# Gathering the mixing matrices as quarter rows on 128 partitions, and x issued from ScalarE's queue

## The chip, the cores and the metric

One Trainium2 chip, one core. Times are device microseconds of that core. The profile is of one profiled execution; times quoted as medians are of unprofiled executions of the same kernel.

## What is computed

x is a batch of 32 blocks of 32 channels by 256. Each block has an index from 1 to 198 that picks one of 200 mixing matrices of 32x32 (`weights[conditions]`), and the channels are mixed with it:

```
w = weights[conditions]                      # (32, 32, 32)
y = einsum('bct,bcd->bdt', x, w)             # (32, 32, 256), 1024 tokens of 256
```

On the 1024 tokens y runs a mixture of experts: scores are `sigmoid(y @ gate_w.T)`, the two best of eight experts by score plus a bias are chosen for each token, each expert computes `silu(s*y @ w1.T) * (s*y @ w3.T) @ w2.T` with the token's score s, and a shared expert (sw1, sw2, sw3) computes the same without a score for all tokens. The result is x + the routed experts + the shared one.

## The kernel before

Tokens are laid out as 8 tiles of 128 (four blocks of 32 channels each), in two groups of 512 tokens. There are five engines with a program each, ordered by semaphores written out by hand; no planner.

The start goes like this. SyncE (SP) loads the 32 indices onto 32 partitions (L215), then the first half of x (L216). GpSimd (POOL) waits for the indices and gathers with one indirect DMA 32 rows of 4 KB, one matrix a partition (L257, `cond_rows`). When that instruction has been worked off, `gather_started` lets SP go on with the second half of x (L219), the gate (L220), the expert bias broadcast to 128 partitions (L221), the shared expert's weights (L222), the routed weights in two loads (L224) and the residual (L225). VectorE (DVE) clears `cond_diag` and `gate_split` (L383, L384), waits for the gather, and transposes (L386) in 32x32 blocks so that the channel c comes onto the partition:

```
dve.transpose(cond_turned[:], cond_rows[:].rearrange("b c d -> b d c"))
```

The result is on 32 partitions. Eight copies of 32x128 elements put it onto the diagonals of `cond_diag`, so that one 128x128 matrix a tile mixes four blocks: five of the copies on DVE (L390, L392), three on ScalarE (ACT, L326, L328). The first group's mix needs three of DVE's and one of ACT's.

TensorE (PE) runs 15 matmuls on zeros (L530) from the start. Then it mixes (L538): 2 groups x 2 halves of 256 x 4 tiles, each a float32 matmul of 128x128 that the trace shows as two, 32 in all, in the order (g, m). ACT works in program order: three diagonal copies, the gate's cast (L331), the casts of the shared weights (L305, L308), and then after each (g, m) the cast of the mixed x from PSUM (`xt_hi`, L339). DVE takes the low part (`xt_lo`, L401). PE goes on with eight gate passes (L548, the last of them put behind the first pass of the shared expert), the shared expert's products (L576), the routing's small matmuls and the rest. The scores go to DVE, which picks the experts; the chosen scores go to DRAM (L227) and come back broadcast (`scale`, L233) before the first routed expert can be scaled (L496). From there on PE works through the experts, and at the end results are copied out (L378, L524) and stored (L249).

Of the kernel before, what the change touches and what calls it, by code (L numbers as in the profile page):

```python
# [28 lines left out]
F32 = mybir.dt.float32  # L29
# [8 lines left out]
P = 128  # L38
# [3 lines left out]
TILES = TOKENS // P  # L42
PER_TILE = P // CH
GROUPS = 2
GT = TOKENS // GROUPS
# [4 lines left out]
W13 = 2 * W1  # L50
WCOLS = W13 + DIM
PAIRS = EXPERTS // 2
KEY_BASE = float(2 ** 23)
# [3 lines left out]

def adaln_ffn_kernel(nc, x, index, cond_w, bias, gate, weights, residual, scratch, out):
    with ExitStack() as ctx:
# [15 lines left out]
        gate_in = sb("gate_in", [P, KT, EXPERTS])  # L75

# [3 lines left out]
        score = sb("score", [P, TILES, EXPERTS])  # L80
        bias_sb = sb("bias_sb", [P, EXPERTS])
        w_in = sb("w_in", [P, EXPERTS + 1, WCOLS])
        residual_sb = sb("residual_sb", [P, KT, TOKENS])
# [50 lines left out]
        x_loaded = [sem(f"x_loaded{g}") for g in range(GROUPS)]  # L134
        gate_loaded = sem("gate_loaded")
        shared_loaded = sem("shared_loaded")
        routed_loaded = sem("routed_loaded")
# [68 lines left out]

        turned = cond_turned[:].rearrange("c d (i j) -> c i d j", j=PER_TILE)

        def diag_block(g, j):

            return cond_diag[j * CH:(j + 1) * CH, g * GTILES:(g + 1) * GTILES, j * CH:(j + 1) * CH]

        @block.sync
        def _(sp):
            sp.dma_start(index_sb[:], index).then_inc(index_loaded, 16)  # L215
            sp.dma_start(x_in[:, 0:GTILES, :], x[:, 0:GTILES, :]).then_inc(x_loaded[0], 16)  # L216

            sp.wait_ge(gather_started, 1)
            sp.dma_start(x_in[:, GTILES:TILES, :], x[:, GTILES:TILES, :]).then_inc(x_loaded[1], 16)  # L219
            sp.dma_start(gate_in[:], gate).then_inc(gate_loaded, 16)  # L220
            sp.dma_start(bias_sb[:], bias.partition_broadcast(P)).then_inc(gate_loaded, 16)  # L221
            sp.dma_start(w_in[:, 0, :], weights[:, 0, :]).then_inc(shared_loaded, 16)  # L222
            for e in (1, 1 + PAIRS):
                sp.dma_start(w_in[:, e:e + PAIRS, :], weights[:, e:e + PAIRS, :]).then_inc(routed_loaded, 16)  # L224
# [28 lines left out]
        @block.gpsimd  # L253
        def _(pool):

            pool.wait_ge(index_loaded, 16)
            pool.indirect_dma_start(  # L257
                out=cond_rows[:].rearrange("b c d -> b (c d)"), out_offset=None,
                in_=cond_w, in_offset=bass.IndirectOffsetOnAxis(ap=index_sb[:].bitcast(U32), axis=0),
                engine_sem=gather_started,  # L260
            ).then_inc(cond_gathered, 16)
            pool.memset(identity[:], 0.0).then_inc(constants_blank, 1)
            pool.memset(within[:], 1.0).then_inc(constants_blank, 1)
            pool.memset(eights[:], 8.0).then_inc(constants_ready, 1)
            pool.memset(order[:], 0).then_inc(constants_ready, 1)
            pool.iota(falling_i[:], pattern=[[-1, EXPERTS]], base=EXPERTS - 1,
                      channel_multiplier=0).then_inc(constants_ready, 1)
            pool.wait_ge(constants_blank, 2)
            pool.affine_select(out=identity[:], in_=identity[:], compare_op=ALU.not_equal, fill=1.0,
                               base=0, pattern=[[-1, P]], channel_multiplier=1).then_inc(constants_ready, 1)  # L270
            pool.memset(within[:, :, 0:1], 0.0).then_inc(constants_ready, 1)

            def w13_low(turn, slot, source):
                for which in range(2):
                    pool.wait_ge(w13_hi_ready, turn * 2 + which + 1)
                    part = slice(which * W1, (which + 1) * W1)
                    pool.tensor_tensor(w13_lo[slot][:, part], w_in[:, source, part], w13_hi[slot][:, part].bitcast(F32),  # L277
                                       ALU.subtract).then_inc(w13_lo_ready, 1)

            def w2_low(turn, slot, source):  # L280
                pool.wait_ge(w2_hi_ready, turn + 1)
                pool.tensor_tensor(w2_lo[slot][:], w_in[:, source, W13:WCOLS], w2_hi[slot][:].bitcast(F32),
                                   ALU.subtract).then_inc(w2_lo_ready, 1)

            def pair(turn):

                first, then, next_ = (expert_of(pool, turn + k) for k in range(3))
                w13_low(turn + 1, 0, bass.ds(then + 1, 1))
                w2_low(turn, 1, bass.ds(first + 1, 1))
                w13_low(turn + 2, 1, bass.ds(next_ + 1, 1))  # L290
                w2_low(turn + 1, 0, bass.ds(then + 1, 1))

            w13_low(0, 0, 0)
            w2_low(0, 0, 0)
            w13_low(1, 1, bass.ds(expert_of(pool, 1) + 1, 1))
            running = pairs_to_run(pool)
            pair(1)
            further_pairs(pool, running, lambda i: pair(i * 2 + 1))

        @block.scalar  # L300
        def _(act):
            def w13_high(slot, source):
                for which in range(2):
                    part = slice(which * W1, (which + 1) * W1)
                    act.copy(w13_hi[slot][:, part], w_in[:, source, part]).then_inc(w13_hi_ready, 1)  # L305

            def w2_high(slot, source):
                act.copy(w2_hi[slot][:], w_in[:, source, W13:WCOLS]).then_inc(w2_hi_ready, 1)  # L308

# [9 lines left out]


            act.wait_ge(warm_zeroed, 1)
# [3 lines left out]
            act.wait_ge(cond_turned_ready, 1)  # L325
            act.copy(diag_block(0, 3), turned[:, 0:GTILES, :, 3]).then_inc(diag_ready[0], 1)  # L326
            for j in (2, 3):
                act.copy(diag_block(1, j), turned[:, GTILES:TILES, :, j]).then_inc(diag_ready[1], 1)  # L328
            act.wait_ge(gate_loaded, 32)
            act.wait_ge(gate_zeroed, 1)  # L330
            act.copy(gate_split[:, :, 0:EXPERTS], gate_in[:]).then_inc(gate_hi_ready, 1)  # L331
            act.wait_ge(shared_loaded, 16)
            w13_high(0, 0)
            w2_high(0, 0)

# [15 lines left out]
            act.wait_ge(routed_loaded, 32)  # L351
            w13_high(1, bass.ds(expert_of(act, 1) + 1, 1))
            high_step(1, 1)
            running = pairs_to_run(act)

            def pair(turn):
# [4 lines left out]
                silu_step(n, 2)  # L361
                w13_high(0, bass.ds(then + 1, 1))
                high_step(n, 2)
                w2_high(1, bass.ds(first + 1, 1))
                silu_step(n + 1, 3)
                high_step(n + 1, 3)
                silu_step(n + 2, 4)
                w13_high(1, bass.ds(next_ + 1, 1))
                high_step(n + 2, 4)
                w2_high(0, bass.ds(then + 1, 1))  # L370
                silu_step(n + 3, 5)
# [9 lines left out]
        def _(dve):  # L381
            dve.memset(warm[:], 0.0).then_inc(warm_zeroed, 1)  # L382
            dve.memset(cond_diag[:], 0.0).then_inc(diag_zeroed, 1)  # L383
            dve.memset(gate_split[:].bitcast(F32), 0.0).then_inc(gate_zeroed, 1)  # L384
            dve.wait_ge(cond_gathered, 16)
            dve.transpose(cond_turned[:], cond_rows[:].rearrange("b c d -> b d c")).then_inc(cond_turned_ready, 1)  # L386
            dve.wait_ge(cond_turned_ready, 1)
            dve.wait_ge(diag_zeroed, 1)
            for j in (0, 1, 2):
                dve.tensor_copy(diag_block(0, j), turned[:, 0:GTILES, :, j]).then_inc(diag_ready[0], 1)  # L390
            for j in (0, 1):
                dve.tensor_copy(diag_block(1, j), turned[:, GTILES:TILES, :, j]).then_inc(diag_ready[1], 1)  # L392
            dve.wait_ge(gate_hi_ready, 1)
            dve.tensor_tensor(gate_split[:, :, EXPERTS:2 * EXPERTS], gate_in[:],
                              gate_split[:, :, 0:EXPERTS].bitcast(F32), ALU.subtract).then_inc(gate_lo_ready, 1)
# [12 lines left out]
            def then(instruction, done=None):  # L408
# [12 lines left out]
            then(dve.tensor_tensor(biased[:], score[:],  # L421
                                   bias_sb[:].rearrange("p (o e) -> p o e", o=1).to_broadcast(grid), ALU.add))
            for t in range(TILES):
# [273 lines left out]
```

## Time and profile before

| | |
|---|---|
| unprofiled, median of 3 | 68.61 us (68.27 to 68.64) |
| profiled execution: span, first to last instruction | 67.5 us |
| its own time beside the span | not listed apart from the three above; the median stands 1.1 us over the span |
| PE busy | 58.3 us, 86% |
| DVE, ACT, POOL busy | 40.4, 26.7, 15.8 us |
| mean granted clock of PE | 0.949 |

The span counts from the first to the last instruction of any engine. The granted clock has two levels, 1.0 (2.4 GHz) and 0.5 (1.2 GHz); before the first change on record the table prints 1.0. Busy times of PE are of modelled ends: matmuls overlap, so the pace is read from start to start.

### The profile page before, as it was taken

The page shows a single profiled execution, that of the slowest core. Times are in us where ns is not written, and L with a number is a line of the kernel's source. Part 1 is how long each engine was busy: PE and PEld are TensorE (multiplying, and loading weights), DVE is VectorE, ACT ScalarE, POOL GpSimd, SP SyncE. Part 2 cuts the span into 40 slices and gives each one's busy share as a digit, 9 for nine tenths or more (in the row PEclk, how much of TensorE's full clock was granted, in tenths as well). Part 3 has the DMA queues.
Part 4 walks back from the last instruction along what each step waited for, and adds up shares of the span by engine and source line. Part 5 has one row for each costly group of instructions (what it writes and reads, how often), then busy time and mean ns, then how long its engine had stood idle before and what let it go on. Part 6 is the DMA issues. An engine that isn't in the chain of part 4 may idle for free.

```text
span 67.5 us, 875 instructions
## 1 busy us (share of the span) xinstructions
PE 58.3 (86%) x246; PEld 43.8 (65%) x246; DVE 40.4 (60%) x83; ACT 26.7 (40%) x53; POOL 15.8 (23%) x29
## 2 busy tenths in 40 slices
PE   2999207999999999999959999999999999999800
PEld 1333007999868867588827688878888887888400
DVE  3400496053603979592099999986849488495520
ACT  5300025483553824700057355623753352536400
POOL 1460000191000000620009604640282008600000
PEclk9999995555999999999999999999999999999999
DMA  0576999999951000048602950000000000000393
GB/s 0 165 233 199 180 275 388 439 401 430 439 214 63 0 0 15 14 143 216 228 34 102 325 189 15 0 0 0 0 0 15 0 0 0 10 0 0 148 364 109
DMA packets 2486, 9.03 MB, mean 134 GB/s; under 512 B 592, under 2 KB 656, under 8 KB 2096
## 3 DMA queue, kind: packets, MB, share of 16 engines
q1 hardware_dynamic: 2432, 8.83, 36.7%
q0 software_dynamic: 48, 0.13, 0.8%
q8 instruction: 3, 0.05, 0.3%
q14 instruction: 3, 0.02, 0.2%
HBM read 7.88 MB, written 1.08 MB: 133 GB/s over the span
## 4 chain that ended last, share of the span: by engine, by line
PE 64%; DMA 20%; DVE 6%; issue 2%; SPq 1%; ACT 1%; ACTq 0%
PE a_ps L576 17%; PE out_ps L599 17%; PE b_ps L576 16%; PE out_ps L538 10%; DMA scale<-scratch 8%; DMA cond_rows<-cond_w,index_sb 7%; DVE cond_turned L386 3%; DMA scratch<-chosen_t 3%; DMA index_sb<-index 2%; PE a_ps L548 1%; PE b_ps L548 1%; DVE cond_diag L390 1%; DVE sa L496 1%; DVE result L524 1%; SPq L205 1%
## 5 line engine op out<-in xcount | busy, mean ns | idle before, releaser
L277 POOL TENSOR_TENSOR w_lo<-w_in,w_hi 128x256 fp32r<-128x256 f32 x12 | 9.7, 828 | 39.5 <-ACT w_hi L305 39.5
L318 ACT CAST hid_hi<-hidden 128x512 fp32r<-128x512 f32 x10 | 6.2, 623 | 10.3 <-DVE hidden L503 8.8
L538 PE MATMUL out_ps<-cond_diag,x_in 128*128 128x128 f32 x32 | 6.7, 404 | 3.4 <-DVE cond_diag L390 3.4
L313 ACT ACTIVATE silu<-sa 128x512 f32<-128x512 f32 x8 | 5.1, 634 | 11.0 <-DVE sa L496 11.0
L447 DVE TENSOR_TENSOR hid_lo<-hidden,hid_hi 128x512 fp32r<-128x512 f32 x10 | 7.9, 794 | 2.1 <-ACT hid_hi L318 2.1
L496 DVE TENSOR_TENSOR sa<-a_ps,scale 128x512 f32<-128x512 f32 x8 | 5.5, 686 | 6.1 <-PE a_ps L576 3.2
L538 PEld LDWEIGHTS out_ps<-cond_diag,x_in 128*128 128x128 f32 x32 | 6.5, 316 | 3.9 <-issue 3.9
L576 PE MATMUL a_ps<-xt_hi,w_hi 128*128 128x512 f32 x20 | 8.0, 401 | 0.9 <-ACT w_hi L305 0.8
L599 PE MATMUL out_ps<-hid_hi,w_hi 128*128 128x512 f32 x20 | 8.0, 400 | 0.0
L576 PE MATMUL b_ps<-xt_hi,w_hi 128*128 128x512 f32 x20 | 7.9, 397 | 0.0
L576 PE MATMUL b_ps<-xt_lo,w_hi 128*128 128x512 f32 x20 | 7.9, 396 | 0.0
L599 PE MATMUL out_ps<-hid_hi,w_lo 128*128 128x512 f32 x20 | 7.9, 396 | 0.0
L576 PE MATMUL a_ps<-xt_lo,w_hi 128*128 128x512 f32 x20 | 7.9, 393 | 0.0
L530 PE MATMUL a_ps<-warm 128*128 128x512 bf16 x15 | 6.0, 585 | 1.2 <-DVE warm L382 1.2
L503 DVE TENSOR_TENSOR hidden<-silu,sb 128x512 f32<-128x512 f32 x8 | 6.3, 782 | 0.8
L599 PE MATMUL out_ps<-hid_lo,w_hi 128*128 128x512 f32 x20 | 6.7, 401 | 0.0
L576 PE MATMUL a_ps<-xt_hi,w_lo 128*128 128x512 f32 x20 | 6.6, 401 | 0.0
L576 PE MATMUL b_ps<-xt_hi,w_lo 128*128 128x512 f32 x20 | 6.2, 391 | 0.0
L500 DVE TENSOR_TENSOR sb<-b_ps,scale 128x512 f32<-128x512 f32 x8 | 5.5, 684 | 0.1
L576 PEld LDWEIGHTS a_ps<-xt_hi,w_hi 128*128 128x128 f32 x20 | 3.8, 188 | 2.5 <-DVE sb L500 1.2
L401 DVE TENSOR_TENSOR xt_lo<-out_ps,xt_hi 128x512 fp32r<-128x512 f32 x4 | 2.8, 692 | 4.4 <-ACT xt_hi L339 4.4
L305 ACT CAST w_hi<-w_in 128x256 fp32r (+1 forms) x12 | 4.2, 399 | 2.5 <-DMA w_in<-weights 1.6
(80 smaller groups left out, 72.5 us busy)
## 6 DMA issues: line engine op xcount, KB each, us to landing
w_in<-weights SPq DMA_DIRECT2D x2, 1536.0 KB, 11.5
scale<-scratch SPq DMA_DIRECT2D x4, 512.0 KB, 5.0
x_in<-x SPq DMA_DIRECT2D x2, 512.0 KB, 4.5
residual_sb<-residual SPq DMA_DIRECT2D x1, 1024.0 KB, 15.0
out<-result SPq DMA_DIRECT2D x4, 256.0 KB, 2.5
w_in<-weights SPq DMA_DIRECT2D x1, 384.0 KB, 6.8
scratch<-chosen_t SPq DMA_DIRECT2D x1, 32.0 KB, 1.8
index_sb<-index SPq DMA_DIRECT2D x1, 0.1 KB, 1.6
```

Of the source, the lines that this page charges most:

```text
L277: pool.tensor_tensor(w13_lo[slot][:, part], w_in[:, source, part], w13_hi[slot][:, part].bitcast(F32), ALU.subtract).then_inc(w13_lo_ready, 1)
L305: act.copy(w13_hi[slot][:, part], w_in[:, source, part]).then_inc(w13_hi_ready, 1)
L313: act.activation(silu[k % 2][:], sa[k % 2][:], ACT.Silu).then_inc(silu_ready, 1)
L318: act.copy(hid_hi[k % HBUFS][:], hidden[k % 2][:]).then_inc(hid_hi_ready, 1)
L447: dve.tensor_tensor(hid_lo[k % HBUFS][:], hidden[k % 2][:], hid_hi[k % HBUFS][:].bitcast(F32), ALU.subtract).then_inc(hid_lo_ready, 1)
L496: dve.tensor_tensor(sa[k % 2][:], a_ps[k % 2][:], span, ALU.mult).then_inc(sa_ready, 1)
L500: dve.tensor_tensor(sbb[k % 2][:], b_ps[k % 2][:], span, ALU.mult).then_inc(sb_ready, 1)
L503: dve.tensor_tensor(hidden[k % 2][:], silu[k % 2][:], sbb[k % 2][:], ALU.mult).then_inc(hidden_ready, 1)
L530: pe.matmul(a_ps[0][:], warm[:, 0:P], warm[:], start=True, stop=True)
L538: last = pe.matmul(out_ps[m][g][:, i * P:(i + 1) * P], x_in[:, t, m * P:(m + 1) * P], cond_diag[:, t, :], start=True, stop=True)
L576: last = pe.matmul(bank[:], wv[slot][:, col:col + HID], xv[:, m, g * GT:(g + 1) * GT], start=(i == 0), stop=(i == len(passes) - 1))
L599: last = pe.matmul(out_ps[m][g][:], wv[slot][:, m * P:(m + 1) * P], hv[k % HBUFS][:], start=first and i in (0, 2), stop=final and hv is hi ...
```

## The change

The gather table is rearranged on the host: each matrix, with c last, is cut into four quarter rows of 8x32 numbers, and the table is ordered (quarter, state). The index list is repeated on the host so that partition j*32 + i*4 + q holds the index of block j of tile i. GpSimd makes the partition's number with an iota, VectorE turns it into 200 * (p mod 4) with two operations ahead of its clearing of `cond_diag`, GpSimd adds the index, and the gather takes 128 rows of 1 KB. The transpose then reads and writes 256 contiguous elements on each of 128 partitions. The eight diagonal copies remain, on the same engines and in the same order, each from its own 32 partitions.

x is loaded by ScalarE, both halves at the start of its program, no longer by SyncE and no longer waiting for the gather. Gate, bias (repeated on the host to 128 rows) and the shared weights are one tensor `first` of 792 numbers a partition and one load, behind the wait for the gather. The routed weights and the residual follow it. The reading of weights by GpSimd and ScalarE takes a slice of `first_in` or `w_in`, with the same shapes.

```diff
-        index_sb = sb("index_sb", [BATCH, 1], I32)
-        cond_rows = sb("cond_rows", [BATCH, CH, CH])
-        cond_turned = sb("cond_turned", [CH, CH, BATCH])
+        index_sb = sb("index_sb", [P, 1], I32)
+        quarter = sb("quarter", [P, 1], I32)
+        row_sb = sb("row_sb", [P, 1], I32)
+        cond_rows = sb("cond_rows", [P, QROWS * CH])
+        cond_turned = sb("cond_turned", [P, QROWS * CH])
...
-        turned = cond_turned[:].rearrange("c d (i j) -> c i d j", j=PER_TILE)
+        turned = cond_turned[:].rearrange("p (r i q) -> p i r q", r=QROWS, i=TILES)
+
+        def turned_block(g, j):
+            return turned[j * CH:(j + 1) * CH, g * GTILES:(g + 1) * GTILES]
...
             sp.dma_start(index_sb[:], index).then_inc(index_loaded, 16)
-            sp.dma_start(x_in[:, 0:GTILES, :], x[:, 0:GTILES, :]).then_inc(x_loaded[0], 16)
-
             sp.wait_ge(gather_started, 1)
-            sp.dma_start(x_in[:, GTILES:TILES, :], x[:, GTILES:TILES, :]).then_inc(x_loaded[1], 16)
-            sp.dma_start(gate_in[:], gate).then_inc(gate_loaded, 16)
-            sp.dma_start(bias_sb[:], bias.partition_broadcast(P)).then_inc(gate_loaded, 16)
-            sp.dma_start(w_in[:, 0, :], weights[:, 0, :]).then_inc(shared_loaded, 16)
-            for e in (1, 1 + PAIRS):
+            sp.dma_start(first_in[:], first).then_inc(first_loaded, 16)
+            for e in (0, PAIRS):
                 sp.dma_start(w_in[:, e:e + PAIRS, :], weights[:, e:e + PAIRS, :]).then_inc(routed_loaded, 16)
...
+            pool.iota(quarter[:], pattern=[[0, 1]], base=0, channel_multiplier=1).then_inc(quarter_ready, 1)
             pool.wait_ge(index_loaded, 16)
+            pool.wait_ge(quarter_ready, 3)
+            pool.tensor_tensor(row_sb[:], index_sb[:], quarter[:], ALU.add).then_inc(row_ready, 1)
+            pool.wait_ge(row_ready, 1)
             pool.indirect_dma_start(
-                out=cond_rows[:].rearrange("b c d -> b (c d)"), out_offset=None,
-                in_=cond_w, in_offset=bass.IndirectOffsetOnAxis(ap=index_sb[:].bitcast(U32), axis=0),
+                out=cond_rows[:], out_offset=None,
+                in_=cond_w, in_offset=bass.IndirectOffsetOnAxis(ap=row_sb[:].bitcast(U32), axis=0),
                 engine_sem=gather_started,
             ).then_inc(cond_gathered, 16)
...
-
+            for g in range(GROUPS):
+                part = slice(g * GTILES, (g + 1) * GTILES)
+                act.dma_start(x_in[:, part, :], x[:, part, :]).then_inc(x_loaded[g], 16)
             act.wait_ge(warm_zeroed, 1)
...
-            act.wait_ge(gate_loaded, 32)
+            act.wait_ge(first_loaded, 16)
             act.wait_ge(gate_zeroed, 1)
...
             dve.memset(warm[:], 0.0).then_inc(warm_zeroed, 1)
+            dve.wait_ge(quarter_ready, 1)
+            dve.tensor_scalar(quarter[:], quarter[:], QUARTERS - 1, None, ALU.bitwise_and).then_inc(quarter_ready, 1)
+            dve.wait_ge(quarter_ready, 2)
+            dve.tensor_scalar(quarter[:], quarter[:], float(STATES), None, ALU.mult).then_inc(quarter_ready, 1)
             dve.memset(cond_diag[:], 0.0).then_inc(diag_zeroed, 1)
             dve.memset(gate_split[:].bitcast(F32), 0.0).then_inc(gate_zeroed, 1)
             dve.wait_ge(cond_gathered, 16)
-            dve.transpose(cond_turned[:], cond_rows[:].rearrange("b c d -> b d c")).then_inc(cond_turned_ready, 1)
+            dve.transpose(cond_turned[:], cond_rows[:]).then_inc(cond_turned_ready, 1)
```

## Rows read from the trace of the kernel before

**Rows 1.** The page: busy time by engine, and strips of 40 slices of 1.69 us.

```profile
PE 58.3 (86%) x246; PEld 43.8 (65%) x246; DVE 40.4 (60%) x83; ACT 26.7 (40%) x53; POOL 15.8 (23%) x29
...
PE   2999207999999999999959999999999999999800
...
PEclk9999995555999999999999999999999999999999
```

**Rows 2.** The chain that ended last, in order of time: start us, us, what.

```profile
0.75 1.59 DMA index_sb<-index
...
2.62 5.05 DMA cond_rows<-cond_w,index_sb
...
7.70 1.91 DVE cond_turned L386
...
9.62 0.25 DVE cond_diag L390
...
10.60 6.68 PE out_ps L538 x32
...
25.61 1.85 DMA scratch<-chosen_t
...
28.44 5.23 DMA scale<-scratch
```

**Rows 3.** Timeline of PE, 34.5 to 36 us: start, us, instruction [idle before <-releaser].

```profile
35.49 0.47 PE L576 MATMUL a_ps<-xt_hi,w_hi 128*128 128x512 f32 x1 [0.78 <-ACT w_hi L305]
```

**Rows 4.** Stretches: length, busy us and instructions by engine, granted clock, DMA.

```profile
9.80:10.00 0.20, 0.00 (x0) 0.00 (x0) 0.17 (x2) 0.20 (x1) 0.00 (x0) 0.50 0.82 292
...
16.60:16.80 0.20, 0.20 (x4) 0.20 (x4) 0.09 (x1) 0.08 (x1) 0.00 (x0) 0.93 1.08 451
```

**Rows 5.** Timeline of PE, three short windows: warm-up's end, mix early, mix late.

```profile
5.44 1.72 PE L530 MATMUL a_ps<-warm 128*128 128x512 bf16 x5
...
13.29 2.77 PE L538 MATMUL out_ps<-cond_diag,x_in 128*128 128x128 f32 x12
...
16.67 0.50 PE L538 MATMUL out_ps<-cond_diag,x_in 128*128 128x128 f32 x3
```

**Rows 6.** Issue to landing: of x_in's two loads, w_in's three, gate and bias.

```profile
DMA to landing us min/median/max: 3.9/4.5/5.0
...
DMA to landing us min/median/max: 6.8/10.0/13.1
...
gate_in<-gate SPq DMA_DIRECT2D x1, 8.0 KB, 3.7
```

**Rows 7.** Timeline of the other engines and SP's queue, 0 to 28 us.

```profile
1.22 0.41 SPq L216 DMA_DIRECT2D x_in<-x  x1
...
2.62 0.98 POOL L257 DMA_INDIRECT cond_rows<-cond_w,index_sb  x1 [2.17 <-DMA index_sb<-index]
...
3.64 0.33 SPq L219 DMA_DIRECT2D x_in<-x  x1
...
4.02 0.12 POOL L266 IOTA falling_i<- 1x8 int32 x1
...
4.48 1.45 SPq L221 DMA_DIRECT2D bias_sb<-bias  x1
...
6.45 1.04 SPq L224 DMA_DIRECT2D w_in<-weights  x2
...
9.69 0.41 ACT L326 COPY cond_diag<-cond_turned 32x128 f32<-32x128 f32 x1 [7.44 <-DVE cond_turned L386]
...
12.78 0.71 ACT L305 CAST w_hi<-w_in 128x256 fp32r<-128x256 f32 x2 [1.59 <-DMA w_in<-weights]
...
26.99 0.72 ACT L305 CAST w_hi<-w_in 128x256 fp32r x2 [0.95 <-DVE order L470]
```

**Rows 8.** Stretches of 1 us, same columns as rows 4.

```profile
3.00:4.00 1.00, 1.00 (x4) 0.34 (x3) 0.00 (x0) 0.00 (x0) 0.97 (x5) 1.00 0.88 287
4.00:5.00 1.00, 1.00 (x3) 0.30 (x2) 0.00 (x0) 0.00 (x0) 0.43 (x3) 1.00 0.68 221
```

More of the change, by code:

```diff
@@ L43 @@
 PER_TILE = P // CH
+QUARTERS = 4
+STATES = 200
+QROWS = CH // QUARTERS
 GROUPS = 2
@@ L51 @@
 WCOLS = W13 + DIM
+GATE_AT = WCOLS
+BIAS_AT = GATE_AT + KT * 8
+FIRST = BIAS_AT + 8
 PAIRS = EXPERTS // 2
@@ L55, with adaln_ffn_kernel @@
 WARM_UP = 15
-def adaln_ffn_kernel(nc, x, index, cond_w, bias, gate, weights, residual, scratch, out):
+def adaln_ffn_kernel(nc, x, index, cond_w, first, weights, residual, scratch, out):
     with ExitStack() as ctx:
@@ L276, in w13_low @@
                     part = slice(which * W1, (which + 1) * W1)
-                    pool.tensor_tensor(w13_lo[slot][:, part], w_in[:, source, part], w13_hi[slot][:, part].bitcast(F32),
+                    pool.tensor_tensor(w13_lo[slot][:, part], source[:, part], w13_hi[slot][:, part].bitcast(F32),
                                        ALU.subtract).then_inc(w13_lo_ready, 1)
@@ L287, in pair @@
                 first, then, next_ = (expert_of(pool, turn + k) for k in range(3))
[L288 to L295, printed above, removed]
+                w13_low(turn + 1, 0, routed_in(then))
+                w2_low(turn, 1, routed_in(first))
+                w13_low(turn + 2, 1, routed_in(next_))
+                w2_low(turn + 1, 0, routed_in(then))
+            w13_low(0, 0, first_in)
+            w2_low(0, 0, first_in)
+            w13_low(1, 1, routed_in(expert_of(pool, 1)))
             running = pairs_to_run(pool)
@@ L304, in w13_high @@
                     part = slice(which * W1, (which + 1) * W1)
-                    act.copy(w13_hi[slot][:, part], w_in[:, source, part]).then_inc(w13_hi_ready, 1)
+                    act.copy(w13_hi[slot][:, part], source[:, part]).then_inc(w13_hi_ready, 1)
             def w2_high(slot, source):
-                act.copy(w2_hi[slot][:], w_in[:, source, W13:WCOLS]).then_inc(w2_hi_ready, 1)
+                act.copy(w2_hi[slot][:], source[:, W13:WCOLS]).then_inc(w2_hi_ready, 1)
             def silu_step(n, k):
@@ L361, in pair @@
                 silu_step(n, 2)
-                w13_high(0, bass.ds(then + 1, 1))
+                w13_high(0, routed_in(then))
                 high_step(n, 2)
-                w2_high(1, bass.ds(first + 1, 1))
+                w2_high(1, routed_in(first))
                 silu_step(n + 1, 3)
@@ L367, in pair @@
                 silu_step(n + 2, 4)
[L368 removed]
+                w13_high(1, routed_in(next_))
                 high_step(n + 2, 4)
[L370 removed]
+                w2_high(0, routed_in(then))
                 silu_step(n + 3, 5)
@@ L678 @@
     gate = np.asarray(L0_ffn_gate_w).T.reshape(KT, P, EXPERTS).transpose(1, 0, 2)
+    bias = np.tile(np.asarray(L0_ffn_expert_bias).reshape(1, EXPERTS), (P, 1))
+    first = np.concatenate([weights[:, 0], gate.reshape(P, KT * EXPERTS), bias], axis=1)
+    index = np.asarray(itok_B_1_198).reshape(TILES, PER_TILE).T
+    index = np.repeat(index.reshape(BATCH, 1), QUARTERS, axis=0)
+    cond_w = np.asarray(L0_cond_weights).transpose(0, 2, 1).reshape(STATES, QROWS, QUARTERS, CH).transpose(2, 0, 1, 3)
     arrays = {
         "x": x_tiles,
-        "index": np.asarray(itok_B_1_198).reshape(BATCH, 1),
-        "cond_w": np.asarray(L0_cond_weights).reshape(-1, CH * CH),
-        "bias": np.asarray(L0_ffn_expert_bias),
-        "gate": gate,
-        "weights": weights,
+        "index": index,
+        "cond_w": cond_w.reshape(-1, QROWS * CH),
+        "first": first,
+        "weights": weights[:, 1:],
         "residual": residual,
```

40 lines of the change are left out of this document (22 added, 18 removed).

## The prediction

> **What bounds the kernel now.** Read the page first: TensorE (PE) is busy 86% of the span, and its strip has one hole, in the fifth and sixth slice [rows 1]. The clock strip shows that the slices after that hole run at the half level. So the time is the start of TensorE's work, its pace, and two things later on that could hold it up. The chain of waits gives the start [rows 2]: the index lands 1.59 us after its issue at 0.75, the gather of the mixing matrices takes 5.05 us from 2.62, the transpose 1.91, then three copies, and the 32 matmuls of the mix begin at 10.60. From there the chain is almost all PE. Its only long piece of another kind is the scale's way through DRAM (1.85 and 5.23 us), after which PE has stood still for 0.78 us [rows 3]. That piece starts from results of PE, so it moves with the mix. I treat all that follows the mix as one block that shifts with the mix's end.
>
> The mix's pace is the second quantity. The warm-up ends at 5.44 + 1.72 = 7.16, so PE idles 3.4 us until 10.60. The granted clock goes from 1.0 (2.4 GHz) to 0.5 (1.2 GHz) at 9.8, 2.6 us after PE stopped, and returns at 16.6, 6.0 us into the mix [rows 1, 4]. At the half level twelve mix matmuls take 2.77 us: less one drain of 0.42, eleven spacings of 0.214. At full level three take 0.50 with a drain of 0.27: spacings of 0.11 [rows 5]. So 32 matmuls cost 6.8 us at half level, 3.6 at full level; measured were 6.68, nearly the first. The clock is worth up to 3.1 us, more than the transpose.
>
> **The sum.** The profiled execution spans 67.5 us. Its whole time isn't given apart from the three runs; the median is 68.61, so I count 1.1 us around the span. A time below is 68.6 less what the span loses. For the start of the mix:
>
> Index: it now goes to 128 partitions instead of 32, in four times as many pieces of 4 B, and x is issued beside it from another queue instead of behind it. Quiet landings are 1.59 (32 partitions) and 1.85 (the scratch store, 64 partitions) [rows 2]; the gate, 128 partitions beside x, took 3.7 [rows 6]. Ends: 0 and +2.1 us. I take +0.3, near the quiet rows, since x's first data can arrive no earlier than the index's.
>
> Row numbers: GpSimd (POOL) adds a column of 128 numbers and waits for itself. A small POOL instruction is 0.12 (the iota), a full 128x256 subtraction 0.73 [rows 7]; ends 0.1 and 0.8 with the hand-over, taken 0.25. Behind it on POOL stand only the gather and the constants, which nobody needs before the routing, after the mix.
>
> Gather instruction: 0.98 for 32 rows of 4 KB [rows 7], now 128 rows of 1 KB. Ends 0.98 and 3.9 (by rows). I take 1.2: one instruction, the same bytes. The gather now starts at 2.62 + 0.3 + 0.25 = 3.2 and is issued by 4.4.
>
> Gather's landing: before, 4.1 us passed between the instruction's end at 3.60 and the landing, with the second half of x issued at 3.64 right beside it [rows 2, 7]. A quiet DMA needs 1.6 to 1.9; x's two halves needed 3.9 and 5.0 [rows 6]. Now x is issued as a whole at about 0.75 and 1.2, and at the 221 to 287 GB/s that the queues moved then [rows 8] its 1 MB is in by 6 to 7 us. The gather meets the first half of that only, but in four times the pieces. Ends 1.6 and 5.0, taken 3.3: landing at 7.7, where it is now. The added cost ahead of it and the earlier x cancel.
>
> Transpose: 1024 elements a partition, read with a stride, become 256 read in a row. A quarter of 1.89 is 0.47; ends 0.25 (a 128-element copy, doubled less its fixed part) and 0.6. Gain 1.4. The Trainium skill ("Vector Engine (DVE) Microarchitecture Reference", section 3.8, the reshape front-end) has the transposing array sustain one element per cycle and lane. At its 0.96 GHz ("VectorE: DVE Perf Modes", Specifications) that makes 1.07 us of the old one, where the row has 1.89, and an estimate of 0.27 for the new: the sum by it would be 0.2 us better.
>
> Diagonal copies: 128 elements on 32 partitions as before, the source now in runs of four. VectorE's three and the hand-over stay at 10.60 - 9.62 = 0.98 [rows 2]; plus or minus 0.2.
>
> The mix starts at 7.7 + 0.47 + 0.02 + 0.98 = 9.2 instead of 10.6: 1.4 gained. The idle of PE shrinks from 3.4 to 2.0.
>
> Clock: before, the level fell 2.6 us after the warm-up ended. Now PE is at work again by then. I take it that the clock stays at full: 3.6 instead of 6.7, 3.1 gained. Ends: 3.6 and 6.8 for the mix.
>
> What else is then late? ScalarE (ACT) works in order: three diagonal copies at 0.41 (until 9.5), the gate's cast 0.21, three casts of the shared weights 1.1, and only then the casts of the mixed x, 0.59 each. Before, it waited 1.59 us for the shared weights, until 12.78, although the half-speed mix hid that [rows 7]. They were issued at 5.9 behind x, gate and bias, the bias's issue alone holding the queue 1.45 us, and took 6.8 us [rows 6, 7]. Now gate, bias and shared weights are one load, issued when the gather has been, about 4.4, with only x ahead. It lands between 3.7 us later (the gate's row: 8.1) and 6.8 us later (11.2). In the first case ACT begins the casts of x at 10.9, ends the fourth just after the mix at 13.4, VectorE's low part (0.69) is there at 14.1, and PE needs it at 12.8 + 7 gate passes + one = 14.7 (0.23 each): no wait. In the second the casts run from 12.5 to 14.9, the last low part is there at 15.6: 0.9 late. I take 0.2. Total gain 1.4 + 3.1 - 0.2 = 4.3: 64.3 us.
>
> Edits at nothing: VectorE's two operations on the quarter (0.15 each) delay the clearing of the diagonal, over at 2.2, while its reader waits until 7.7 [rows 7]; uncovered they cost 0.4. ACT's two issues (0.41 each) push its table load to 2.9, and its next task is at 8. The routed weights and the residual are issued 1.6 us earlier; their first reader stands at 26.99 (22.7 after the shift), and they landed by 20.6 (issued by 7.5, 13.1 at most) and land earlier now [rows 6, 7].
>
> **Rivals.** (a) The clock falls all the same, since PE has resumed only shortly before 9.8. For it: after its start at 1.2 the warm-up needed until past 5.4 to reach full speed (five matmuls in 1.72 us there, already mixed), and 0.78 of idle at 34.7 left the clock alone (its strip shows 9 there) [rows 1, 3], so only idles of 0.8 and 3.4 us are on show, and 2.0 lies between. Then a few matmuls run at full, most at half, and the rest at full again, as PE works without pause: middle of 3.6 and 6.8, 5.2. Gain 1.4 + 1.5 = 2.9: 65.7.
>
> (b) The gather lands about 1 us later than now (its 1 KB pieces slow, or GpSimd needing 2 us for 128 rows). Mix at 10.2, idle 3.0, clock at half as before: gain 0.4 to 1.5 us, as the clock comes back sooner or not: 67.6.
>
> (c) Slower: index and gather stand behind x. The place is the index's landing. Before, the index was alone in its queue ahead of x; now x comes from ACT's queue in the same moment, and every small piece can have a 4 KB piece of x before it. If the index lands with the first half of x, at 1.22 + 3.9 = 5.1 [rows 6, 7], it is 2.8 us late, the mix starts at 12.0, 1.4 later than before, and the whole of it at half clock: 70.0. It decides from 1.4 us of delay on. Against it: the index is 512 bytes, and with x alone in flight the DMA engines were busy 0.68 to 0.88 of the time [rows 8], so some room was left. The Trainium skill ("DMA: Bandwidth & Descriptors", section "Issuing engines are not separate DMA queues") says that DMAs of several issuers run on the same engines and interleave, and that issuing from several saves the sequencer's time only. By it the move of x to ACT brings no bandwidth and gives up the order that kept the index first. No row here shows two issuing queues at once at this place.
>
> (d) ACT's table load is put ahead of its DMA issues: x is then issued at 2.0, lands by 7, and the index has the engines alone. Worth 0.3 us either way, inside the ranges.
>
> **How the numbers follow.** Forecast 0.43, (a) 0.27, (b) 0.19, (c) 0.11. Forecast 64.3, its own range 63.4 (transpose and landing at their better ends, 0.9) to 65.2 (0.9 for the late weights). The range for 8 in 10 goes from 63.4 through (a) into (b): to 67.5. A difference under 0.5% (0.34 us) can't be told from none: faster 0.83, same 0.07 (the worst part of (b)), slower 0.10.
>
> **What would show it.** Each step has its row in the changed profile: the index's landing under 2.0 us, the gather's start near 3.2 and its landing near 7.7, the transpose near 0.47, the first mix matmul near 9.2, the granted clock 1.0 from 7 to 13, mix spacings of 0.11, the ACT cast of the shared weights not waiting. A clock of 0.5 anywhere in the mix makes it (a); a mix that starts after 10 makes it (b) or (c), told apart by when the index landed. It is wrong as a whole if the scale's way doesn't shift along, so that the 0.78 us of idle grows.

## The result

| | before | changed |
|---|---|---|
| executions, us | 68.27, 68.38, 68.61, 68.64 | 66.39, 66.59, 66.69, 69.07 |
| median | 68.50 | 66.64 |
| span of the profiled execution | 67.5 | 64.6 |
| its mean granted clock | 0.949 | 0.974 |

Medians are of all executions; a ratio leaves out those more than 1.5% above the quickest of the same kernel, here the 69.07. The ratio of this first comparison is 0.971 (95% interval 0.9675 to 0.9749), a gain of 1.9 us where 4.3 were forecast. The slowest execution of the changed kernel shows where one has to look: its span was 66.9 at a mean clock of 0.949, the other three had 64.3 to 64.6 at 0.973 or 0.974.

The changed kernel's page, with the strip that answers to [rows 1]:

```profile
span 64.6 us, 878 instructions
...
PEclk9999999558999999999999999999999999999999
```

Its chain in order of time (start us, us, what), against [rows 2]:

```profile
0.75 4.20 DMA index_sb<-index
5.51 3.24 DMA cond_rows<-cond_w,row_sb
10.11 5.44 PE out_ps L561 x32
```

Its timeline, against [rows 7]:

```profile
0.75 0.90 ACTq L340 DMA_DIRECT2D x_in<-x  x2
...
5.03 0.19 POOL L273 TENSOR_TENSOR row_sb<-index_sb,quarter 128x1 int32<-128x1 int32 x1 [4.05 <-DMA index_sb<-index]
5.51 1.12 POOL L275 DMA_INDIRECT cond_rows<-cond_w,row_sb  x1 [0.29 <-POOL row_sb L273]
...
8.77 0.45 DVE L409 STREAM_TRANSPOSE cond_turned<-cond_rows 128x256 f32<-128x256 f32 x1 [6.07 <-DMA cond_rows<-cond_w,row_sb]
...
9.31 0.29 ACT L346 COPY cond_diag<-cond_turned 32x128 f32<-32x128 f32 x1 [6.14 <-DVE cond_turned L409]
...
10.38 0.70 ACT L323 CAST w_hi<-first_in 128x256 fp32r<-128x256 f32 x2
```

TensorE's own timeline, with the idle ahead of the mix:

```profile
1.20 5.09 PE L553 MATMUL a_ps<-warm 128*128 128x512 bf16 x15 [1.20 <-DVE warm L401]
10.11 5.44 PE L561 MATMUL out_ps<-cond_diag,x_in 128*128 128x128 f32 x32 [3.82 <-DVE cond_diag L413]
```

And stretches of it (columns as in [rows 4]), where the level changes:

```profile
11.20:11.40 0.20, 0.20 (x4) 0.20 (x3) 0.00 (x0) 0.20 (x2) 0.20 (x1) 1.00 0.29 123
11.40:11.60 0.20, 0.20 (x4) 0.20 (x3) 0.00 (x0) 0.20 (x1) 0.20 (x2) 0.67 1.12 430
14.80:15.00 0.20, 0.20 (x3) 0.20 (x3) 0.00 (x1) 0.17 (x1) 0.00 (x0) 0.80 1.44 614
```

Four things are to be seen. First, the transpose went from 1.91 us to 0.45, as said. Second, the index, 1.59 us before, now takes 4.20, so the gather starts at 5.51 instead of 2.62 and the mix at 10.11 instead of 10.60: of 1.4 us forecast at this place, 0.5 came. Third, the mix takes 5.44 us instead of 6.68, since the clock is at 0.5 for 3.4 us (11.5 to 14.9) and not for 6.8: 1.2 of the 3.1 forecast. Fourth, the idle before the mix didn't shrink from 3.4 to 2.0 us but grew to 3.8, as the warm-up ended at 6.29 (7.15 before) and the mix began at 10.11; and the clock fell 1.4 us after TensorE was at work again. The mix ends at 15.55 instead of 17.28, 1.7 earlier. The span lost 2.8: the other 1.1 comes at the scale's load, which took 5.2 us in the profile of before and 4.2 in this one; PE stood still for 0.78 behind it there [rows 3] and not here.

### The profile page after: what moved, and what is told of

Read it like the earlier page. It is cut to its first block, busy times and chain, and to the rows that moved or that the text cites. A ratio compares the mean times of both kernels' runs of the same rounds, so it can differ in the third digit from the quotient of the medians.

```text
span 64.6 us, 878 instructions
## 1 busy us (share of the span) xinstructions
PE 55.9 (86%) x246; PEld 42.4 (66%) x246; DVE 38.6 (60%) x85; ACT 26.2 (41%) x53; POOL 16.3 (25%) x31
## 3 DMA queue, kind: packets, MB, share of 16 engines
q10 hardware_dynamic: 288, 1.05, 5.2%
## 4 chain that ended last, share of the span: by engine, by line
PE 79%; DMA 12%; DVE 3%; issue 1%; POOL 0%
PE a_ps L599 22%; PE out_ps L622 22%; PE b_ps L599 22%; PE out_ps L561 8%; DMA index_sb<-index 7%; DMA cond_rows<-cond_w,row_sb 5%; PE a_ps L571 1%; PE b_ps L571 1%; DVE result L547 1%; DVE cond_diag L413 1%; PE out_ps L633 1%; DVE cond_turned L409 1%; PE out_ps L643 0%; POOL row_sb L273 0%; PE out_ps L648 0%
## 5 line engine op out<-in xcount | busy, mean ns | idle before, releaser
L295 POOL TENSOR_TENSOR w_lo<-w_in,w_hi 128x256 fp32r<-128x256 f32 x10 | 8.3, 854 | 30.5 <-ACT w_hi L323 30.5
L561 PE MATMUL out_ps<-cond_diag,x_in 128*128 128x128 f32 x32 | 5.4, 350 | 3.8 <-DVE cond_diag L413 3.8
L561 PEld LDWEIGHTS out_ps<-cond_diag,x_in 128*128 128x128 f32 x32 | 5.3, 262 | 4.3 <-issue 4.3
L553 PE MATMUL a_ps<-warm 128*128 128x512 bf16 x15 | 5.1, 515 | 1.2 <-DVE warm L401 1.2
L622 PEld LDWEIGHTS out_ps<-hid_hi,w_hi 128*128 128x128 f32 x20 | 3.8, 188 | 1.3 <-issue 0.4
```

Of the source, the lines that this page charges most:

```text
L295: pool.tensor_tensor(w13_lo[slot][:, part], source[:, part], w13_hi[slot][:, part].bitcast(F32), ALU.subtract).then_inc(w13_lo_ready, 1)
L553: pe.matmul(a_ps[0][:], warm[:, 0:P], warm[:], start=True, stop=True)
L561: last = pe.matmul(out_ps[m][g][:, i * P:(i + 1) * P], x_in[:, t, m * P:(m + 1) * P], cond_diag[:, t, :], start=True, stop=True)
L622: last = pe.matmul(out_ps[m][g][:], wv[slot][:, m * P:(m + 1) * P], hv[k % HBUFS][:], start=first and i in (0, 2), stop=final and hv is hi ...
```

## The experiments

Times are medians; in brackets the lowest and highest. "Around" is a profiled execution's time less its span.

### Where the index's time goes

**Changed, x from SyncE behind the index (e1).**

```diff
             sp.dma_start(index_sb[:], index).then_inc(index_loaded, 16)
+            for g in range(GROUPS):
+                part = slice(g * GTILES, (g + 1) * GTILES)
+                sp.dma_start(x_in[:, part, :], x[:, part, :]).then_inc(x_loaded[g], 16)
...
-            for g in range(GROUPS):
-                part = slice(g * GTILES, (g + 1) * GTILES)
-                act.dma_start(x_in[:, part, :], x[:, part, :]).then_inc(x_loaded[g], 16)
```

> The changed kernel with x issued by SyncE again, both halves behind the index and ahead of the wait for the gather; everything else as changed. Theory Q (two issuing queues: x's 4 KB pieces get between the index's): the index lands in under 2.2 us from issue instead of 4.20, the gather starts near 3.3 instead of 5.5, and competes with x, so it lands near 8.0 instead of 8.75; mix starts near 9.3. Theory P (it is the 128 small pieces themselves): the index still needs about 4 us. On the time around the span (median less span, 1.1 us before, 2.1 changed): if ScalarE's DMA queue costs it, it is back at 1.1 and the time is about 65.0; if not, it stays at 2.1 and the time is about 66.

**Changed, x from ScalarE once the index has landed (e2).**

```diff
+            act.wait_ge(index_loaded, 16)
             for g in range(GROUPS):
```

> The changed kernel with x still issued by ScalarE, but only once the index has landed. Theory Q: the index lands in under 2.2 us, gather starts near 3.3; x is issued at 2.9 and lands at about 8, beside the gather, which lands near 8.0. Theory P: index still 4 us, x at 5, all later than changed. The time around the span: 2.1 us if using ScalarE's queue costs it, then total about 66; 1.1 if the cost came from x and index being issued in the same moment.

**Before, with x's two loads from ScalarE's queue at its start (e4).** Both of x's loads leave SyncE's queue, the second from behind the wait for the gather, and stand as two loads at the start of ScalarE's program, as in the changed kernel.

> The kernel before with nothing but x's two loads moved to ScalarE's queue at its start. Theory Q: the index (32 pieces) lands later than 1.59 us, between 2.5 and 4.2; theory P: 1.6 to 1.8. The gather is then free of x and lands about 3.2 us after its start (changed: 3.24). If ScalarE's queue costs 1 us outside the span, the time around the span is 2.1 and the whole is slower than before, about 69.5; if not, about 68.5.

The chains of e1, e2 and e4, in this order:

```profile
0.75 2.04 DMA index_sb<-index
3.35 3.52 DMA cond_rows<-cond_w,row_sb
8.23 3.81 PE out_ps L561 x32
```

```profile
0.75 2.03 DMA index_sb<-index
3.34 5.52 DMA cond_rows<-cond_w,row_sb
```

```profile
0.75 3.52 DMA index_sb<-index
4.55 2.94 DMA cond_rows<-cond_w,index_sb
```

With [rows 2] this is a table of two by two for the index: 32 pieces 1.59 us with x behind them in the same queue and 3.52 with x from ScalarE's queue in the same moment; 128 pieces 2.04 and 4.20. In e2 nothing else is under way and it is 2.03, so x behind the index in its own queue costs it nothing. The small pieces cost 0.45, x from the other queue 1.9 to 2.2. Theory Q holds, P falls as the main cause. What stays open is how much of this is the other queue and how much the moment: from ScalarE x was issued at 0.75, from SyncE at 1.21, and no run has x issued by ScalarE half a microsecond after the index.

e2 shows the same for the gather: its x is issued at 2.81 and runs beside the gather, which lands 5.5 us after its start, where e1's, with x issued 1.6 us earlier, takes 3.5. e1's mix starts at 8.23, a microsecond better than expected, behind an idle of 1.1 us and with the clock full; e2's at 10.22. Times: e1 63.70 (63.21 to 64.18), 1.3 us under the better of its two expectations, e2 67.26 (66.71 to 68.95), 1.3 above its own, e4 67.43 (66.81 to 68.13), 1.1 under, the kernel before on that chip 66.57, but between 64.10 and 67.76.

On the time outside the span the expectation missed. It is 1.9 in e1 without any DMA of ScalarE, and 1.8 to 2.1 in every profiled execution from the changed kernel's on. It isn't the queue.

### The quarter rows alone (e3)

The kernel before with the index on 128 partitions, the iota, the three small operations, the gather of 1 KB rows and the short transpose, and nothing else of the change:

```diff
+            pool.iota(quarter[:], pattern=[[0, 1]], base=0, channel_multiplier=1).then_inc(quarter_ready, 1)
             pool.wait_ge(index_loaded, 16)
+            pool.wait_ge(quarter_ready, 3)
+            pool.tensor_tensor(row_sb[:], index_sb[:], quarter[:], ALU.add).then_inc(row_ready, 1)
...
-            dve.transpose(cond_turned[:], cond_rows[:].rearrange("b c d -> b d c")).then_inc(cond_turned_ready, 1)
+            dve.transpose(cond_turned[:], cond_rows[:]).then_inc(cond_turned_ready, 1)
```

> The kernel before with nothing but the quarter rows (gather of 128 rows of 1 KB, iota and add, short transpose); x, gate, bias, shared weights as before from SyncE. Transpose 0.45 instead of 1.89, three copies 0.71 instead of 0.83, add and hand-over +0.5, gather instruction 1.1 instead of 0.98. If 128 pieces of 1 KB cost no more than 32 of 4 KB beside x, the gather lands 0.9 us later at most than 7.7 (8.4) and the mix starts at 9.8; time 67.5 to 68.0 with the clock falling as before. If the small pieces are what is slow, it lands past 9.5 and the kernel is no faster than 68.5. Time around the span 1.1.

Measured 65.67 (64.26 to 66.25). The gather started at 3.35 and the transpose already at 6.39, 3 us after the gather's start, where the kernel before needs 5.05: 128 pieces of 1 KB are not slow. The expectation had the clock fall as before; here the idle before the mix was 0.8 us and the clock stayed full. The mix began at 7.73, 2.9 us earlier than in the first profile of the kernel before, and the median followed by 0.9, of which a part is the clock: the one execution of the kernel before at a full clock on this chip took 64.10, and the quickest of e3 64.26. Its waits (engine, line, what it waited for: us in total, times, longest) say where the rest went:

```profile
ACT gate_split L347 <- DMA bias_sb<-bias: 2.8, 1, 2.8
...
PE a_ps L568 <- ACT xt_hi L355: 1.7, 1, 1.7
```

ScalarE casts the mixed x behind the gate and the shared weights, and these come at their old time. So an early mix needs earlier shared weights as well.

### The same kernels again (e5, e6)

No edit; a second profile of each and six or more executions on one chip.

> The kernel before, unchanged, profiled once more. Theory N (its first profile was an execution with the scale's load and the clock both at their bad end): the time around the span is about 2 us, as in the four experiments (1.8 to 2.1), the span 66 to 67, and the scale's load lands after 4.2 to 4.8 instead of 5.23 us. Theory F (the change itself costs 1 us outside the span): around the span 1.1 again, the scale at 5.2, span 67.5.

> The changed kernel, unchanged, so that it is timed beside the others on one chip. Index landing 3.5 to 4.5 us, mix start near 10.1, a stretch of 3.4 us at half clock within the mix; 1.5 to 2 us faster than before. Between the executions the time differs by as much as the half-clock stretch moves, 1 to 2 us.

The kernel before took 65.95 (64.69 to 68.17), and as the partner of this comparison 66.94 (64.21 to 68.97, one more, unexplained, at 112.42); the changed one 66.62 (64.53 to 68.24). Side by side on this chip the two can't be told apart: the 1.5 to 2 us expected between them didn't come. The page and the chain of e5:

```profile
PEclk9999999999999999999999999999999999999999
```

```profile
2.63 4.35 DMA cond_rows<-cond_w,index_sb
...
9.91 3.81 PE out_ps L538 x32
```

The same program with the same 3.44 us of idle between warm-up and mix, 0.7 us earlier: in the first profile the clock fell at 9.8 and the mix took 6.68 us, here it didn't fall and the mix took 3.81. Its time was 64.98 and its span 63.2, where 66 to 67 had been expected. In e6 the idle was 3.53, the clock full too, the time 64.53. Theory N holds in what it says of the time around the span: each of the profiled executions after the first took 1.8 to 2.1 us more than its span, so that the one behind all my rows took 69.3 to 69.6 by estimate, about a microsecond more than the median I put it against.

### Holding the clock (e7, e8, e10)

> The changed kernel with 28 warm-up matmuls instead of 15, so that TensorE works until 9 to 10 us. Theory C (the idle between warm-up and mix is what takes the clock, and the mix's clock is worth what the spacings say): granted clock 1.0 from the warm-up to the end, the mix 3.6 to 3.8 us instead of 5.4, and 1.5 to 2 us faster than the changed kernel: about 64.8. Rival: something else holds the mix or what follows (the cast of the shared weights on ScalarE), then the mix shrinks but the time by under 0.7 us.

> The changed kernel with x from SyncE's queue behind the index, and 19 warm-up matmuls instead of 15. Index 2.0 us, mix start 8.2 to 8.6, clock 1.0 throughout, mix 3.6 to 3.8; 63.5 (the same with 15 warm-up matmuls was 63.7, its clock up already), about 2.5 to 3 us under the changed kernel and with less spread. If the fourteen-odd microseconds ahead of the mix are bound elsewhere, it is no faster than the changed kernel.

> The kernel before with 27 warm-up matmuls instead of 15. Theory C: the clock stays at 1.0 across the idle, the mix takes 3.8 us in every execution, the executions agree within 0.5 us instead of 4, at 65.3 (the profile of the kernel before whose clock never fell: 64.98). The whole change, both with full clock, is then worth 65.3 less 64.67 (the changed kernel with 28), 0.6 us: nearly all of it from the earlier shared weights. If instead the change has a gain that the full clock doesn't hide, this one stands at 66.5 or more.

The edit is one constant in e7 and e10: `WARM_UP` from 15 to 28 and to 27. e8 is e1 with 19. The chain of e7, whose clock is full throughout:

```profile
10.02 3.81 PE out_ps L561 x32
```

e7: 64.68 (64.43 to 64.72), 1.9 us under e6, as expected. The spread of 3.7 us in e6 is 0.3 here on the same chip, and in e6 the times go with the mean clock: 64.5 and 64.7 at 1.0, 67.0 to 68.2 at 0.947 or 0.948. So that spread was the clock, and theory C holds. e8: 63.78 (63.46 to 64.12), no better than e1 with 15 on another chip (63.70), whose idle is already short. e10, on another chip: 64.75 (63.91 to 65.65), 0.55 under its expectation, beside 66.59 for the kernel before with 15. Its executions lie 1.7 us apart, not within 0.5, at mean clocks of 0.987 to 1.0: not all of the spread is the clock.

### Parts at a held clock (e11, e12, e9)

> The kernel before with gate, bias and shared weights in one load and nothing else of the change (x from SyncE, its second half behind the gather, gather of 32 rows), 27 warm-up matmuls. Theory W (PE's waits between the mix and the gate passes come from ScalarE's late casts of the shared weights): 0.4 to 0.6 us faster than the kernel before with 27 warm-up matmuls, and ScalarE's cast of the shared weights no longer waits for a DMA. Rival: the gather or x carry the gain, and it is the same as that kernel within 0.1.

```diff
             sp.dma_start(x_in[:, GTILES:TILES, :], x[:, GTILES:TILES, :]).then_inc(x_loaded[1], 16)
-            sp.dma_start(gate_in[:], gate).then_inc(gate_loaded, 16)
-            sp.dma_start(bias_sb[:], bias.partition_broadcast(P)).then_inc(gate_loaded, 16)
-            sp.dma_start(w_in[:, 0, :], weights[:, 0, :]).then_inc(shared_loaded, 16)
+            sp.dma_start(first_in[:], first).then_inc(first_loaded, 16)
```

e11 took 64.68 (64.33 to 65.06) beside e10's 64.75: the rival's outcome, no gain. The reason is in e10, whose ScalarE didn't wait for the shared weights either, while e5's did, for 1.2 us, and PE's first gate passes with it. The one load takes away a wait that only some executions have: in e5 the first seven gate passes took 2.16 us, in e10 1.62.

> The kernel before with the quarter rows alone, and 17 warm-up matmuls (the mix is ready earlier). Mix start at 7.7 to 8.3, 1.7 to 2.2 us earlier than in the kernel before. Theory W: the gain doesn't come through: PE waits 1.5 us or more for the casts of x, which stand on ScalarE behind the gate and the shared weights landing at 11.6; time 64.8 to 65.3. Rival: the mix's start bounds, time 63.5.

e12 is e3 with 17 warm-up matmuls: 65.43 (64.56 to 67.46), the mix from 8.02, PE then idle 2.0 us for the casts. In the profiled execution, the 67.46, the clock was 0.5 from 15.9 to 19.3, a fall two microseconds after this second idle had ended:

```profile
PEclk9999999998569999999999999999999999999999
```

Theory W holds, and more than that: at 65.43 against e10's 64.75 the quarter rows alone are no gain over the kernel before with a long warm-up, though the mix starts 1.9 us earlier.

> The changed kernel with x from SyncE as before (first half behind the index, second half behind the gather, ahead of the one load), quarter rows and one load kept, 17 warm-up matmuls. The gather lands earlier than with x as a whole ahead of it (6.4 instead of 6.9 to 7.0), so the mix starts at 7.8; the one load is issued 0.35 us later, lands near 8.5, ahead of ScalarE's need. Time 63.3 against 63.78 of x as a whole from SyncE with 19; if the second half of x is late for the second group of the mix (needed at 9.5), or the scale's load bounds, 63.8.

e9's edit to e1: the second half of x stands behind the wait for the gather, and 17 warm-up matmuls. 64.36 (63.65 to 65.29), a miss by 1 us, and 0.4 under e10. The gather came early (mix from 7.82), but the one load behind the second half of x took, by the chain,

```profile
4.87 5.83 DMA first_in<-first
```

instead of the 3.4 that it takes in e1, and PE waited 0.8 us for the casts.

### Four kernels on one chip, clock held (e13 to e16)

> The kernel before with 27 warm-up matmuls, on the same chip as the next three: the full-clock base. The clock stays at 1.0; executions within 1 us; 64.7 as on another chip, or a few tenths off.

> The changed kernel with 28 warm-up matmuls, on the same chip as that base. Theory L (the change's gain over the kernel before was nearly all clock): within 0.3 us of the base, since the mix starts at 10.0 in both and only the shared weights come earlier. Theory G (the change has a gain of its own that the two chips hid): 0.6 us or more under the base.

> The kernel before with x's two loads on ScalarE's queue at its start and nothing else of the change, 28 warm-up matmuls. Theory Q (x's queue delays the index): index landing 3.5, mix start 10.4 against 10.0 in the base, 0.3 to 0.6 us slower than the base. Rival: the freed gather makes up for it, the same as the base within 0.2.

> The changed kernel with x back on SyncE's queue behind the index and 19 warm-up matmuls, on the same chip. Theory Q: mix start near 8.3 against 10.0 in the changed kernel at full clock, of which 0.8 to 1.0 us reach the end (the scale's load then stands in the way): 63.8 against 64.7. If the queue was not the cause, within 0.2 of the changed kernel.

| | us | mix starts |
|---|---|---|
| e13: before, 27 warm-up matmuls | 64.39 (64.36 to 65.12) | 9.80 |
| e15: that, x from ScalarE, 28 | 65.12 (64.98 to 65.27) | 10.61 |
| e14: changed, 28 | 64.67 (64.56 to 65.06) | 10.26 |
| e16: changed, x from SyncE behind the index, 19 | 63.34 (62.86 to 63.68) | 8.39 |

The chains of e13, e15, e14 and e16. e13's counts the mix from the modelled end of the warm-up; its first matmul started at 9.80 in the timeline:

```profile
1.20 8.70 PE a_ps L530 x27
9.90 3.71 PE out_ps L538 x32
```

```profile
0.75 3.64 DMA index_sb<-index
4.67 2.98 DMA cond_rows<-cond_w,index_sb
...
10.61 3.81 PE out_ps L539 x32
```

```profile
0.75 4.23 DMA index_sb<-index
5.54 3.36 DMA cond_rows<-cond_w,row_sb
...
10.26 3.81 PE out_ps L561 x32
...
30.08 1.37 PE b_ps L599 x6
...
35.59 1.39 PE a_ps L599 x6
```

```profile
0.75 2.04 DMA index_sb<-index
3.35 3.68 DMA cond_rows<-cond_w,row_sb
...
8.39 3.81 PE out_ps L561 x32
...
28.18 1.37 PE b_ps L599 x6
...
34.30 1.39 PE a_ps L599 x6
```

With the clock full in both, the change as made is worth nothing: 64.67 against 64.39, ranges that overlap. Moving x to ScalarE's queue costs 0.7 us by itself (e15 less e13), and taking it back out of the change gains 1.3 (e14 less e16), both more than expected. Theories L and Q hold. What is left of the change with x in SyncE's queue is worth 1.05 us at a full clock (e13 less e16). Neither of its parts had a gain alone: the one load 0.1 (e11), the quarter rows none (e12).

Of the 1.9 us by which e16's mix starts earlier than e14's, 1.3 reach the end. The last lines of the two chains above show where the rest goes: TensorE is 1.90 us ahead at 28.18 and 1.29 ahead at 34.30. Between them lies the first scaled expert. Its scale is issued at 25.21 in e14 and at 23.35 in e16, still 1.86 us ahead; VectorE, which needs it, gets it 1.29 us ahead (e14, then e16):

```profile
29.17 0.69 DVE L519 TENSOR_TENSOR sa<-a_ps,scale 128x512 f32<-128x512 f32 x1 [1.66 <-DMA scale<-scratch]
```

```profile
27.88 0.69 DVE L519 TENSOR_TENSOR sa<-a_ps,scale 128x512 f32<-128x512 f32 x1 [2.25 <-DMA scale<-scratch]
```

So the same load took 4.0 us in e14 and 4.5 in e16, and ScalarE casts the w_hi that TensorE needs next only after the first scaled result. The chain of e8, the same kernel as e16, names it:

```profile
23.32 4.61 DMA scale<-scratch
...
29.21 0.40 ACT w_hi L326
...
29.75 1.67 PE a_ps L599 x6
```

This load took between 3.5 and 5.2 us in the 18 profiles. Where it took 4.4 us or less, TensorE shows no idle at this step; from 4.6 us on it does, more of it the longer the load: 0.19 us after 4.61 (e8), 0.25 after 4.66 (e1), 0.32 after 4.76 (e4), 0.40 after 4.84 (e3), 0.67 after 5.1 (e9) and 0.78 after 5.23 (the first profile). These mixes start anywhere from 7.7 to 10.6, so it isn't an earlier mix that brings the wait. What makes the load long in one execution and short in another isn't shown.

So the best version is the change with x from SyncE behind the index, and a warm-up that leaves only a short idle before the mix: 63.34 against a median of 67.26 for the kernel before in the same comparison. The ratio, 0.955 (interval 0.947 to 0.964), is against the three quickest of that kernel's eleven executions (65.82 to 66.59) and rests on few. Most of the 3.9 us is the clock: by medians, 2.9 of it the kernel before gets from 12 more warm-up matmuls; on the other chip that was 1.8 (e10).

## Why the prediction was wrong

Its direction was right, its size wrong by more than half: 1.9 us gained where 4.3 were forecast. Two steps failed, the index's landing and the clock in the mix. In the profile the terms came to 0.5 (start) + 1.2 (clock) + 0 (late weights) = 1.7 instead of 1.4 + 3.1 - 0.2 = 4.3; the span lost 1.1 more at the scale, which was in no term, and the medians lay 1 us closer than the spans, since the first profile was slower than its median. That the measured time lies within the stated range is in part luck. The direction was too: at a held clock the same change gains nothing (e14, e13). By its steps:

- **Index: +0.3 taken, ends 0 and +2.1; it was +2.6.** This step failed outright, beyond its own upper end. The argument that x's first data can arrive no earlier than the index's was beside the point: that they are under way together is enough. Rival (c) named the mechanism: the index landed at 4.95, near the 5.1 given there. x itself took 5.2 us from ScalarE's queue (median of its two loads) and 4.4 from SyncE's behind the index (e1), so the move made x no quicker in flight and cost the index 2.2 us. The Trainium skill ("DMA: Bandwidth & Descriptors", "Issuing engines are not separate DMA queues") has DMAs of several issuers interleave on the same engines and only the sequencer's time saved; the trace agrees. I gave the rival 0.11 because 512 bytes seemed little; but 32 pieces were delayed by 1.9 us and 128 by 2.2, so between 128 and 512 bytes the size hardly counts.
- **Rival (c)'s price was wrong too.** It had the mix at 12.0 and the time at 70.0, carrying the delay on to the mix unreduced. By the time the gather's instruction was through, at 6.63, x was all but in (issued from 0.75 to 1.65, landing 4.8 and 5.6 us after issue), and the gather landed 2.1 us after its instruction instead of the 3.3 taken and the 4.1 before. Forecast and rival each had one half of a trade.
- **Row numbers:** 0.25 taken, 0.28 it was: from the index's landing to the gather's start 0.28 before, 0.56 now. **Gather instruction:** 1.2 taken, 1.12. **Transpose:** 0.47 taken, 0.45. It measured 1.76 ns an element read in a row against 1.85 read with a stride. The Trainium skill's rate ("Vector Engine (DVE) Microarchitecture Reference", section 3.8) gave an estimate of 0.27; the measurement decides. **Diagonal copies:** 0.98 taken, 0.86 (10.11 less 9.25).
- **Start of the mix:** 9.2 taken, 10.1 it was: +2.3 from the index, nothing from the row numbers, -0.1 from the instruction, -1.2 from the landing and -0.1 from the copies.
- **Clock: 3.6 us for the mix taken, 5.44 in the profile.** The largest term, and it failed in three ways. First, the idle it was to hold for never came: 3.8 us instead of 2.0, from the late index and from a warm-up that I took to end at 7.15 and that ended at 6.29 (6.1 to 7.2 in the profiles with 15 matmuls). Second, the reason given, that TensorE is at work again before the fall, isn't enough: the clock fell 1.4 us into the mix here, 0.6 in e4, and in e12 two microseconds after an idle of 2.0. So the forecast's own idle might not have kept the clock either. Third, I took one execution's clock for the kernel's: the kernel before with the same idle has an execution without any fall (e5), so a forecast had to be a mixture over both outcomes for both kernels. Rival (a) has the shape of this profile's mix, some matmuls at full, most at half, the rest at full, and 5.2 us for it; but it was priced for a mix from 9.2. By the signs in the prediction, a mix after 10 and a late index, this is rival (c).
- **Base:** 1.1 us around the span was wrong by about 1 by the estimate above, since the profiled execution was slower than the median. It also had the 0.78 of idle for the scale, whose load was the longest of all 18 profiles; the next profile of the same kernel (e5) has 3.5 us for the load and no idle.
- **Late shared weights: 0.2 taken, 0.** The one load was issued at 6.66, not 4.4, and still landed 3.1 us later, before ScalarE asked.
- **The scale's way** did shift along with the mix, as taken: its issue stands 1.75 us earlier, the mix's end 1.73.
- **Edits at nothing** held: the clearing of the diagonal ended at 2.4, the table load at 3.0, and the routed weights were never waited for.

What stays open: why the first comparison had the kernel before at 68.3 to 68.6 in all four executions, when later comparisons have it between 64.1 and 69.0. The first profile's clock fits the slow end; that all four had it isn't shown.

## What to carry to other kernels

A small load that heads the critical chain wants to stand first in its queue with nothing large issued at the same moment from another; moving a large load elsewhere "for free" is a change to the small one. Where TensorE idles a few microseconds ahead of its work, compare kernels with the idle filled by warm-up matmuls first: it narrowed the changed kernel's executions from 3.7 us to 0.3 (e6, e7) and turned an apparent gain of 1.9 us into none. A part that gains nothing alone can still be needed: here the earlier mix and the earlier weights paid only together, and with the index left first. And look whether the profiled execution's own time is the median's before setting a sum against it.

## What the runs showed of the hardware

The landing of a load of 4-byte pieces: 1.59 to 1.60 us (32 pieces) and 2.03 to 2.05 (128), with x behind it in the same queue or nothing beside it; 3.52 to 3.64 and 4.20 to 4.23 beside 1 MB issued from the other queue in the same moment. A gather of 128 KB landed 3.5 us after its start in e1 and 5.5 in e2, where x was issued half a microsecond ahead of it from the other queue. VectorE's float32 transpose took 1.85 ns an element (1024, strided read) and 1.76 (256, in a row). ScalarE's copy of 32x128 went from 0.405 us to 0.293 when its source changed from single numbers 128 bytes apart to runs of four numbers, VectorE's from 0.255 to 0.216; the source's partitions changed with it, and the two weren't separated. GpSimd's gather instruction took 0.98 us for 32 rows and 1.12 for 128. And the clock: after idles ahead of the mix of 3.0 (e2), 3.4 (before), 3.8 (changed) and 4.3 us (e4), and after one of 2.0 behind it (e12), it fell to the half level, between 0.8 us before TensorE's work began again and 2.0 us after; after idles of 3.4 (e5) and 3.5 us (e6), 1.7 (e3) and less it didn't.
